# A two-layer expert kernel: the ReLUs trade engines, and the top-eight search, pair sums and kept x2 move in the turn

**Trace summary.** How to read it: one execution, slowest core, us unless ns; L and a number is a source line. 1 busy time by engine, 2 the same in 40 slices (tenths; PEclk the granted TensorE clock), 3 DMA queues, 4 the chain that set the end, 5 groups by cost and what they waited for, 6 DMA issues and landing times.

```text
span 1000.7 us, 13841 instructions
## 1 busy us (share of the span) xinstructions
PE 815.6 (82%) x4754; PEld 682.6 (68%) x4754; DVE 594.0 (59%) x1454; ACT 598.0 (60%) x1006; POOL 373.3 (37%) x262
## 2 busy tenths in 40 slices
PE   5999999882045789698968969896898789699998
PEld 3878787760024669586857858685777669588878
DVE  3654655238765965577386647747764866563332
ACT  2654555325765676577667666676766676565333
POOL 1211122018876554436265423544462554410000
PEclk9887787685566899899989999998989899799999
DMA  9900000000000000000000000000000000000000
GB/s 314 285 1 1 1 2 1 1 1 1 0 0 1 1 1 1 7 1 1 1 6 0 2 5 2 1 1 6 2 1 0 7 1 2 6 2 1 6 1 6
DMA packets 11013, 16.87 MB, mean 17 GB/s; under 512 B 664, under 2 KB 6976, under 8 KB 10688
## 3 DMA queue, kind: packets, MB, share of 16 engines
q1 hardware_dynamic: 10944, 15.99, 5.0%
HBM read 14.94 MB, written 1.05 MB: 16 GB/s over the span
## 4 chain that ended last, share of the span: by engine, by line
PE 64%; issue 10%; DVE 10%; ACT 8%; POOL 7%; DMA 1%; DVEq 0%; ACTq 0%; SPq 0%; POOLq 0%
PE banks L452 57%; POOL region L388 6%; PE banks L491 4%; ACT region L922 3%; DVE W_both L1282 2%; DVE H L1288 2%; ACT region L912 1%; PE banks L645 1%; DVE top L1256 1%; ACT x1T_all L859 1%; ACT HF L985 1%; DMA region<-in_pR 1%; DVE pairs L1248 1%; ACT G_both L850 1%; PE banks L505 1%
## 5 line engine op out<-in xcount | busy, mean ns | idle before, releaser
L388 POOL TENSOR_TENSOR region<-sim 128x1024 f32<-128x1024 f32 x128 | 279.0, 2205 | 72.2 <-ACT region L922 61.4
L1282 DVE SCALAR_TENSOR_TENSOR W_both<-region,rz_rel,W_both 128x1024 f32<-128x1024 f32 x112 | 201.0, 1794 | 37.3 <-ACT region L922 35.3
L452 PE MATMUL banks<-HF,w_sb 128*128 128x256 f32 x512 | 135.2, 411 | 61.6 <-DVE H L1288 61.6
L912 ACT ACTIVATE region<-region,neg_thr 128x1024 f32<-128x1024 f32 x128 | 145.1, 1147 | 36.7 <-POOL region L388 36.6
L452 PEld LDWEIGHTS banks<-HF,w_sb 128*128 128x128 f32 x512 | 100.5, 206 | 79.7 <-issue 57.8
L985 ACT ACTIVATE HF<-banks,lpack 128x256 f32<-128x256 f32 x256 | 105.5, 474 | 58.5 <-PE banks L452 57.6
L452 PE MATMUL banks<-cT,f_sb 128*128 128x256 f32 x512 | 131.4, 403 | 1.4 <-ACT HF L985 1.4
L452 PEld LDWEIGHTS banks<-f_sb,HF 128*128 128x128 f32 x1024 | 123.7, 192 | 3.4
L452 PE MATMUL banks<-f_sb,HF 128*128 128x128 f32 x1024 | 124.5, 275 | 0.0
L922 ACT ACTIVATE region<-region,dtop 128x1024 f32<-128x1024 f32 x112 | 122.1, 1140 | 0.0
L452 PEld LDWEIGHTS banks<-cT,f_sb 128*128 128x128 f32 x512 | 99.3, 202 | 22.1 <-issue 7.8
(11 more groups left out here) (154 smaller groups left out, 1035.2 us busy)
## 6 DMA issues: line engine op xcount, KB each, us to landing
w_sb<-in_w SPq DMA_DIRECT2D x1, 2048.0 KB, 12.8
f_sb<-in_f SPq DMA_DIRECT2D x1, 2048.0 KB, 15.6
region<-in_wq SPq DMA_DIRECT2D x1, 1024.0 KB, 8.8
region<-in_wqT SPq DMA_DIRECT2D x1, 1024.0 KB, 10.9
w_sb<-in_w SPq DMA_DIRECT2D x1, 1024.0 KB, 8.5
out_x<-acc_f SPq DMA_DIRECT2D x16, 64.0 KB, 1.6
region<-in_pA SPq DMA_DIRECT2D x1, 860.5 KB, 4.5
x1T_all<-in_xT SPq DMA_DIRECT2D x1, 768.0 KB, 7.9
```

The lines of the kernel that those rows point to most:

```text
L388: pool.tensor_tensor(S[h].rearrange("p (i j) -> p i j", i=NK), sim[a][:, h, :].unsqueeze(2).broadcast_to([P, NK, NK]), sim[a][:, PH + h, : ...
L452: return pe.matmul(o, l, r, start=start, stop=stop)
L912: act.activation(S[h], S[h], ACT.Prelu, bias=neg_thr[a][:, h:h + 1], alpha=STEEP).then_inc(h_L, 1)
L1282: v.scalar_tensor_tensor(W[a], E[h], rz_rel[a][:, h:h + 1], W[a], ALU.mult, ALU.add).then_inc(h_w, 1)
```

**Timings so far.**

- median of 3 runs: 1002.56 us (1000.14 to 1007.69)
- profiled execution, own time: 1002.54 us
- span in the profile: 1000.7 us
- granted TensorE clock, mean: 0.875
- busy: PE, DVE, ACT, POOL: 815.6, 594.0, 598.0, 373.3 us
- pair sum (L388) on POOL: 128 of 2205 ns
- prefilter (L912) and exponential (L922) on ACT: 1147 and 1140 ns each
- weighted add (L1282) on DVE: 112 of 1794 ns

**Task.**

```python
# peer layer
sx, ix = top_k(sim[0], 8); sy, iy = top_k(sim[1], 8)
scores, pk = top_k((sx[..., :, None] + sy[..., None, :]).reshape(b, n, H, 64), 8)
h = softmax(scores) * gelu_new(einsum('bnd,bnhkd->bnhk', x, down_embed[indices]))
x = x + einsum('bnhk,bnhkd->bnd', h, up_embed[indices])
# first mixture
xn = rms_w * (x * rsqrt(mean(x * x) + EPS))
gate_w = softmax(xn @ wg_W + wg_b + (genre_embed @ gg_W + gg_b))
h1 = relu(einsum('bsh,ehm->bsem', x, W1) + b1)
h2 = relu(einsum('bsem,emn->bsen', h1, W2) + b2)
c = sum over the best two of gate_w * (einsum('bsen,enh->bseh', h2, W3) + b3)
# second mixture, on c
S = sigmoid(c @ Wg)
h = gelu(einsum('nd,edf->enf', c, W1) + b1)
x = x + sum over the best two of S * (einsum('enf,efd->end', h, W2) + b2)
```

**Patch.** TensorE, ScalarE and VectorE keep all their arithmetic except that the first ReLU of the first mixture goes from ScalarE to VectorE (slots 4 to 10, ahead of most other VectorE work) and the second from VectorE to ScalarE (slots 5 to 12, at the slot's head). On GpSimd five to seven pair sums of the next pair now stand ahead of the copy that keeps x2. The key scores of the next pair move from slot 4 to slot 0 on TensorE, their sums and top-eight search from slots 4, 6 and 7 to slots 1 and 2 on VectorE, with the thresholds apart in slot 6. Transposed weights, peer output and x2T of the first sequence move one slot later, and in slot 3 the prefilters come after x2T's copy on ScalarE.

```diff
@@ GpSimd, turn
-                weigh(t, 0)
                 if more:
                     pair_scores(t + 2, 0, 0)
                     pair_scores(t + 2, 0, 1)
+                weigh(t, 0)
+                if more:
+                    for h in range(2, 7):
+                        pair_scores(t + 2, 0, h)
                 keep_x2(t, 0)
                 if more:
-                    for h in range(2, 5):
-                        pair_scores(t + 2, 0, h)
                     stage_x1(t + 3, 1)
-                    for h in range(5, 7):
-                        pair_scores(t + 2, 0, h)
@@ TensorE, turn
+                    if s == 0 and more:
+                        key_scores(t + 2, 0)
...
-                    if s == 4 and more:
-                        key_scores(t + 2, 0)
...
-                    if s == 9 and peer:
+                    if s == 10 and peer:
                         weights_T(t, 0)
-                    if s == 10 and peer:
-                        peer_out(t)
+                    if s == 11 and peer:
+                        peer_out(t, 0)
                     if s == 12:
-                        if peer:
-                            x2_T(t, 0)
...
+                    if s == 13 and peer:
+                        x2_T(t, 0)
@@ ScalarE
-            def hidden1(Gn, e):
-                act.wait_ge(e_h1, 8 * Gn + e + 1)
-                wait(act, e_h2, 8 * Gn + e - 1)
+            def hidden2(Gn, e):
+                act.wait_ge(e_h2, 8 * Gn + e + 1)
+                wait(act, e_y, 16 * Gn + e - 1)
                 for n in range(2):
-                    m = act.activation(H1[e % 2][:, n, :], bank(2, 256 * n, 256 * n + 256), ACT.Relu,
-                                       bias=L("b1", 2 * e + n, 2 * e + n + 1))
-                m.then_inc(e_r1, 1)
+                    m = act.activation(H2[e % 2][:, n, :], bank(3, 256 * n, 256 * n + 256), ACT.Relu,
+                                       bias=L("b2", 2 * e + n, 2 * e + n + 1))
+                m.then_inc(e_r2, 1)
...
-            EXPS = {4: [4, 5], 5: [6, 7], 6: [8], 7: [9, 10], 8: [11, 12], 9: [13], 10: [14, 15], 11: [16, 17],
-                    12: [18, 19]}
-            STEEPS = {0: [7], 1: [8], 2: [9], 3: [10, 11], 5: [12], 6: [13], 7: [14], 8: [15], 10: [16, 17],
+            EXPS = {4: [4, 5], 5: [6, 7], 6: [8], 7: [9, 10], 8: [11, 12], 9: [13], 10: [14, 15], 11: [16, 17, 18],
+                    12: [19]}
+            STEEPS = {0: [7], 1: [8], 2: [9], 3: [10], 5: [11, 12], 6: [13], 7: [14], 8: [15], 9: [16], 10: [17],
                       11: [18, 19], 13: [20], 14: [21], 15: [22]}
...
-                    if s < 4:
-                        heads(s, STEEPS, steep_pairs)
                     if s == 3 and new:
                         x2_T(t - 1, 1, G1)
                         squares(t - 1, 1)
-                    if s == 4 and new:
-                        hidden1(G1, 0)
+                    if s < 4:
+                        heads(s, STEEPS, steep_pairs)
                     if s == 4 and peer:
                         exp_top(t + 1, 1)
-                    if 4 <= s < 11 and new:
-                        hidden1(G1, s - 3)
+                    if 5 <= s < 13 and new:
+                        hidden2(G1, s - 5)
@@ VectorE
-            def hidden2(Gn, e):
-                v.wait_ge(e_h2, 8 * Gn + e + 1)
-                wait(v, e_y, 16 * Gn + e - 1)
+            def hidden1(Gn, e):
+                v.wait_ge(e_h1, 8 * Gn + e + 1)
+                wait(v, e_h2, 8 * Gn + e - 1)
                 for n in range(2):
-                    m = v.tensor_scalar(H2[e % 2][:, n, :], bank(3, 256 * n, 256 * n + 256),
-                                        L("b2", 2 * e + n, 2 * e + n + 1), 0.0, ALU.add, ALU.max)
-                m.then_inc(e_r2, 1)
+                    m = v.tensor_scalar(H1[e % 2][:, n, :], bank(2, 256 * n, 256 * n + 256),
+                                        L("b1", 2 * e + n, 2 * e + n + 1), 0.0, ALU.add, ALU.max)
+                m.then_inc(e_r1, 1)
@@ VectorE, turn (after)
+            SUMS = {1: 1, 2: 2, 3: 3, 5: 4, 6: 5, 7: 6, 8: 7, 9: 9, 10: 10, 11: 11, 12: 12, 13: 13, 14: 14, 15: 15}
...
+                    if s == 4 and old:
+                        add_expert(G2, 14)
+                    if s == 4 and new:
+                        hidden1(G1, 0)
+                        logits(G1)
+                        logit_max()
+                        minus_logit_max()
+                        hidden1(G1, 1)
+                    if s == 4 and old:
+                        add_expert(G2, 15)
+                    if 5 <= s < 11 and new:
+                        hidden1(G1, s - 3)
...
+                    if peer and s in SUMS:
+                        h = SUMS[s]
+                        add_weights(t + h // 8, h // 8, h % 8)
...
+                        if s == 1:
+                            key_sums(t + 2, 0)
+                            top_keys_of(t + 2, 0)
+                        if s == 2:
+                            pair_sums()
+                            top_pairs(0)
+                        if s == 6:
+                            thresholds(t + 2, 0)
```

More of the change, by code:

```diff
@@ L628, in key_scores @@
                 wait(pe, t_simr, t)
-                wait(pe, t_x2T, t - 2)
+                wait(pe, t_x2T, t - 3 + a)
                 mm(bank(6), x1s[a][:, :], weff[:, :]).then_inc(t_simp, 1)
@@ L646, in weights_T, with peer_out @@
                 m.then_inc(t_Tp, 1)
-            def peer_out(t):
+            def peer_out(t, a):
                 pe.wait_ge(t_PT, t + 1)
                 wait(pe, t_x2T, t)
-                wait(pe, t_simr, min(t + 3, B) if isinstance(t, int) else t + 3)
+                wait(pe, t_simr, min(t + 3 + a, B))
                 for c in range(8):
@@ L764, in turn @@
                     if s == 2 and new:
-                        peer_out(t - 1)
-                    if s == 4 and more:
-                        key_scores(t + 2, 0)
+                        peer_out(t - 1, 1)
                     if s == 4 and new:
@@ L805, in turn @@
                             hidden_f(G1, 0)
-                    if s == 13 and more:
-                        key_scores(t + 3, 1)
+                    if s == 13 and peer:
+                        x2_T(t, 0)
                     if s > 12 and new:
@@ L810, in turn @@
                         outputs2(G1, s - 13)
+                    if s == 13 and more:
+                        key_scores(t + 3, 1)
                     if s == 14 and more:
@@ L1026, in turn @@
                         squares(t - 1, 1)
-                    if s == 4 and new:
-                        hidden1(G1, 0)
+                    if s < 4:
+                        heads(s, STEEPS, steep_pairs)
                     if s == 4 and peer:
                         exp_top(t + 1, 1)
-                    if 4 <= s < 11 and new:
-                        hidden1(G1, s - 3)
+                    if 5 <= s < 13 and new:
+                        hidden2(G1, s - 5)
                     if s == 5 and new:
                         gate1_exp(G1)
+                    if s == 10 and peer:
+                        weights_T(t)
                     if s == 11 and more:
                         exp_top(t + 2, 0)
-                    if 4 <= s < 12:
+                    if 4 <= s < 13:
                         heads(s, STEEPS, steep_pairs)
[L1039 to L1045, removed]
+                        heads(s, EXPS, exp_pairs)
                     if s == 12 and new:
@@ L1053, in turn @@
                         expert_inputs(t + 1, 1)
+                    if s == 13 and peer:
+                        x2_T(t, 0, g)
+                        wait(act, g_msq, g)
+                        squares(t, 0)
                     if s == 14 and more:
                         expert_inputs(t + 2, 0)
-                    if s >= 12:
+                    if s > 12:
                         heads(s, STEEPS, steep_pairs)
@@ L1250, in pair_sums, with top_pairs @@
                                 top_keys[:, PH:16, :].unsqueeze(2).broadcast_to([P, PH, 8, 8]), ALU.add).then_inc(topk, 1)
-            def top_pairs(t, a):
+            def top_pairs(a):
                 v.wait_ge(topk, 3)
@@ L1257, in top_pairs, with thresholds @@
                 m.then_inc(topk, 1)
+            def thresholds(t, a):
                 v.wait_ge(topk, 4)
@@ L1413, in _ @@
             pair_sums()
-            top_pairs(0, 0)
+            top_pairs(0)
+            thresholds(0, 0)
             key_sums(1, 1)
@@ L1417, in _ @@
             top_sums(0, 0)
-            ADDS = {6: [0], 7: [1], 8: [2], 9: [3], 10: [4], 11: [5], 14: [8], 15: [9]}
-            OLD_ADDS = {0: [10], 1: [11], 2: [12], 3: [13], 4: [14, 15]}
+            SUMS = {1: 1, 2: 2, 3: 3, 5: 4, 6: 5, 7: 6, 8: 7, 9: 9, 10: 10, 11: 11, 12: 12, 13: 13, 14: 14, 15: 15}
+            ADDS = {6: 0, 7: 1, 8: 2, 9: 3, 10: 4, 11: 5, 14: 8, 15: 9}
+            OLD_ADDS = {0: 10, 1: 11, 2: 12, 3: 13, 4: 14}
```

(51 more changed lines are left out.)

**Forecast.** TensorE was taken to set a turn's length. Savings of 46, 11, 10 and 13 us made 80 over 600 us, 85 in seven full turns; about a quarter back left 62 net: 940 us, range 915 to 972.

**Effect.** New time over old: 0.9529, so faster.

The kernel after took 958.16 us (median of 4 runs, 947.59 to 961.13) against 1003.12 us (1000.14 to 1007.69) before: ratio 0.9529, 95% interval 0.9443 to 0.9615. The profiled execution took 955.38 us with a span of 953.6 us; mean granted clock 0.89 (0.875 before). PE was busy 806.4 us (815.6 before), so of the 47.1 us by which the span shrank about 38 are time in which TensorE had stood idle, and 9 are the same products in less time, at the higher mean clock.

The account below looks back on a forecast made before the run.

Parts of the forecast that it names:

- The main cause: Head of the first expert layer: putting VectorE's first ReLU ahead and the second on ScalarE removes a 7.55 us stall per turn.
- Of 61.4 us about 46 go: TensorE's waits for VectorE's ReLU between 300 and 900 us: about 46 of 61.4 us were to vanish.
- terms for the copies of cT and x2T: TensorE's waits between 300 and 900 us: about 11 of 23.1 us for cT and 10 of 12.4 for x2T go.
- The clock term: Eight products after the head stall: about 2 us per turn of lower clock regained, 13 us over 6.5 turns.
- A quarter comes back through ScalarE: Expert slots: ScalarE, asked for up to 4.3 us each, becomes the next limit and returns about a quarter of 85 us.
- GpSimd no longer holds pair sums behind x2: ScalarE's queue ahead of cT gets shorter because pair sums no longer wait behind x2; no separate size given.
- The search fills VectorE's free time: Early slots: the search moved there was to fill VectorE's free time; no size given.

**Why the prediction came near, and where its steps failed.**

The prediction was 940 us, 62 us of gain, within 915 to 972; measured were 958 us. The direction and the range held; the steps did not all.

**The main cause was named rightly.** The prediction held that TensorE's 7.55 us stall at the head of the first expert layer comes from the second ReLU standing behind a weighted add and the gate in VectorE's queue, and that giving the first ReLU to VectorE ahead of them, and the second to ScalarE, takes it away. It did: 7.55 us became 0.16, and this is the main cause of the 45 us that the kernel gained. The trade of the two ReLUs alone, with every other move left out, took the kernel to 0.9575 of its time (0.9538 to 0.9611), the whole change to 0.9529 (0.9443 to 0.9615). The moves without the trade gave 0.9670 (0.9633 to 0.9708). The two overlap, because both take work from ahead of that ReLU; their gains, 43 and 33 us, do not add. With the moves alone the head stall fell to 0.20 us although the second ReLU was still VectorE's, at the head of its slot: what takes this stall away is the ReLU's place in the queue. The other engine is not needed for it; it is later in the layer that VectorE then keeps TensorE waiting, 1.68 and 4.99 us in one turn.

**"Of 61.4 us about 46 go" failed: the ReLU term was mis-sized.** The prediction took the stall at the head, about 46 of the 61.4 us that TensorE waited for a ReLU between 300 and 900 us, for a gain. The stall went, but the waits for a ReLU fell only by 4.4 us, to 57.0. In the place of the one stall, and of two waits of 0.5 to 1.4 us behind it, stand three: 3.02 us for VectorE, and 1.26 and 4.15 us for ScalarE in each turn. The prediction summed the waits as if each could be taken away by itself. Here each engine works its queue in order, and behind the wait that went others showed.

**The terms for the copies of cT and x2T were too small in name.** Half of the 23.1 us that TensorE waited for cT and most of the 12.4 us for x2T were to go; all but 0.4 went. For x2T the step was right: with the two prefilters put back ahead of its copy, 8.0 us of that wait returned. For cT it is partly a change of name: with the trade alone the cT wait also went, and 4.89 us for the last expert's second ReLU stood there, at the end of the same queue. Only the sum of the idle time can be read: 14.1 to 14.9 us a turn before, 9.2 after, a gain of 5.3 where the prediction's terms for the three waits came to about 10.

**The clock term was right in size, its place only in part.** About 2 us a turn were forecast for the eight products behind the head stall, and PE's busy time in four full turns fell by 2.4 us on the mean (75.9 to 73.5), at a granted clock of 0.94 to 0.98 instead of 0.91 to 0.94. Those eight take 1.97 instead of 3.75 us. But eight behind the vanished cT wait gained as much (3.45 to 3.76 us before, 1.97 after), which the term left out, and some was lost again behind the new 4.15 us wait, where eight take 2.64 us or more.

**"A quarter comes back through ScalarE" was too little, and the reason only half right.** Of 85 us a quarter was to come back because each slot asks more of ScalarE; the span shrank by 47. ScalarE did become the next limit, but not for the length of its work: in a turn of 82 us it is busy 60.6. It was the order. The change set ScalarE's copy of the transposed weights ahead of a prefilter, two exponentials and a ReLU; ScalarE idled 4.30 us there and TensorE 4.15. With that copy behind the exponentials the kernel took 934.04 us, 0.9320 of before (0.9284 to 0.9355): that one place cost some 20 us.

**"GpSimd no longer holds pair sums behind x2" was true of the sums, and no gain is shown.** The prediction expected a shorter queue of ScalarE ahead of cT from it. GpSimd's hold did move off that queue: in the whole run ScalarE idled 4.3 us for pair sums ahead of its prefilters, where it had been 36.6. But the copy of the weights came into it. With the first sequence's peer output and GpSimd's order put back as before, the kernel took 939.49 us, 0.9342 (0.9280 to 0.9405). There too the copy stands behind its slot's exponential, and against the kernel in which only the copy was moved, 0.9320, the intervals overlap: by itself the later output neither gained nor lost time that these runs can show, and what cost was the place of the copy that came with it.

**"The search fills VectorE's free time" left out GpSimd.** VectorE is busy 58 of the 82 us of a turn and so has free time, and TensorE waits for the search itself in none of the full turns. But some operations of VectorE that fall under a pair sum of GpSimd end only with it. One is dtop, the subtraction that prepares the exponentials, which the change sets in slot 6 with the search's thresholds: it took 1.94 us there and 0.22 elsewhere. Moved out of slot 6, it left the hold to a later operation (1.46 instead of 0.23 us). TensorE's 3.02 us wait for the first ReLU of expert 4, which stands behind them, fell only to 2.31 us, and the full turn stayed at 82 us, because PE's busy time rose by the 0.7 us that the idle time lost, at a granted clock of 0.96 instead of 0.98. The Trainium skill, page "SBUF — State Buffer", section "SBUF: two separate sides", says that GpSimd and certain operations of VectorE, those with two inputs in that memory among them when GpSimd's instruction reads it, share a port pair that one instruction holds to its end while the other waits. By that rule dtop, with two such inputs, would not end before the pair sum, and the trace agrees: it started at 582.22 us within a pair sum of 582.15 to 584.07 and ended at 584.16.

What stays open: how much the early search by itself brings; how much the order of prefilters and x2T in slot 3 does, since putting that order back gave 0.9600 (0.9567 to 0.9632), an interval that overlaps that of the kernel after, and its longer turns were mostly clock; and how much it would bring to put the second ReLU ahead of the weighted add in VectorE's queue and change nothing else, which was not run.

**What to carry to other kernels.**

Where engines work in order, count the idle time of the engine that sets the end over a whole period, not wait by wait: a wait's name is that of whatever came last, and taking it away can uncover the next one in the same queue. Before moving an instruction that waits for another engine, look at what stands behind it in its queue; work that is ready goes ahead of it. Give the operation that feeds the next product the head of its queue on whichever engine takes it, and look at what the third engine is doing then.

**What the runs showed of the hardware that was not expected.**

The price of the same wait differs with the clock. In one turn of the kernel after, a wait of 4.15 us is followed by eight products in 3.75 us, in the next by the same eight in 2.64 us; the first turn took 84.79 us with a granted clock of 0.94, the second 81.96 us with 0.98, and TensorE idled 9.16 us in both. Of the 2.8 us between the two turns, 1.1 are these eight products, and 1.7 the twenty behind the 3.02 us wait earlier in the turn (timeline, TensorE, kernel after):

```profile
520.15 3.75 PE L451 MATMUL banks<-HF,w_sb 128*128 128x256 f32 x8 [4.15 <-ACT H L974]
...
603.27 2.64 PE L451 MATMUL banks<-HF,w_sb 128*128 128x256 f32 x8 [4.15 <-ACT H L974]
```

3.75 us is about twice the 1.89 to 1.97 us of the same products at the higher of the two levels (2.4 against 1.2 GHz). The four runs of the kernel after spread over 1.4%, from 947.59 us at a mean clock of 0.898 to 961.13 us at 0.884, while the kernel whose longest wait in a full turn is 3.02 us spread over 0.3% (933.55 to 936.70 us). It is tempting to say that the long wait is what spreads the runs, but the other kernels do not bear it out: with the prefilters put back, the same 4.15 us wait goes with a spread of 0.3% (966.60 to 969.90 us), and with the first sequence's output early, a wait of 5.87 us goes with three runs within 0.2 us and a fourth 12 us longer (939.33 to 951.63 us). What spreads the runs stays open.
